# A windowed-attention block: scores issued two slots earlier, row maxima in pairs, short dense products placed inside long ones, and the four chunk pairs of a batch unrolled

**Profiler page.** One profiled execution on the slowest core, in us unless ns is written; L12 is line 12 of the kernel. 1 busy time (PEld: TensorE's weight loads), 2 busy tenths in 40 slices (PEclk: granted clock), 3 DMA queues, 4 the chain that ended last, 5 costly groups with the idle time before them and its releaser, 6 DMA issues.

```text
span 3995.2 us, 128731 instructions
## 1 busy us (share of the span) xinstructions
PE 3745.4 (94%) x45177; PEld 2455.0 (61%) x45177; DVE 2342.6 (59%) x7641; ACT 2432.2 (61%) x6842; POOL 1466.9 (37%) x4039
## 2 busy tenths in 40 slices
PE   8999999999999999999999999999999999999997
PEld 6666656666666666656656666666666666566664
DVE  4655655565565665656656555655656655565564
ACT  2666656666666666666666566665666666566564
POOL 3343433333333333333433333333333334334342
PEclk9999999999999999999999999999999999999998
DMA  4111111101111111101011111111111011111110
GB/s 148 44 33 34 44 40 34 45 34 34 51 34 34 38 34 45 37 31 44 34 40 44 34 34 50 34 34 45 33 40 44 31 37 34 43 41 34 34 44 22
DMA packets 103441, 162.03 MB, mean 41 GB/s; under 512 B 14081, under 2 KB 46849, under 8 KB 102738
## 3 DMA queue, kind: packets, MB, share of 16 engines
q1 hardware_dynamic: 102738, 153.05, 11.3%
HBM read 84.31 MB, written 34.64 MB: 30 GB/s over the span
## 4 chain that ended last, share of the span: by engine, by line
PE 80%; issue 9%; DVE 6%; ACT 4%; DVEq 0%; POOL 0%; ACTq 0%; DMA 0%; POOLq 0%; SPq 0%
PE d_bank L906 15%; PE d_bank L910 12%; PE pt_bank L990 11%; PE d_bank L914 11%; PE s_bank L938 9%; PE pv_bank L1019 8%; PE d_bank L917 3%; PE d_bank L924 3%; PE d_bank L899 3%; PE pv_bank L1022 2%; ACT probs L549 2%; DVE acc L789 2%; PE pt_bank L1000 1%; PE pt_bank L998 1%; ACT h2t L527 1%
## 5 line engine op out<-in xcount | busy, mean ns | idle before, releaser
L612 ACT ACTIVATE pts<-pt_bank 128x512 f32<-128x512 f32 (+1 forms) x1024 | 595.3, 581 | 1248.6 <-PE pt_bank L990 1226.3
L906 PE MATMUL d_bank<-ht,wqkv 128*128 128x256 f32 x4160 | 1047.6, 385 | 71.2 <-ACT qt L537 69.9
L549 ACT ACTIVATE probs<-probs,negm 128x272 f32<-128x272 f32 (+1 forms) x2050 | 1035.7, 507 | 38.7 <-DVE negm L756 37.0
L482 POOL TENSOR_SCALAR_AFFINE_SELECT pts<-pts 128x256 f32<-128x256 f32 x896 | 366.0, 408 | 1874.4 <-ACT pts L612 1874.4
L906 PEld LDWEIGHTS d_bank<-ht,wqkv 128*128 128x128 f32 x4160 | 741.8, 191 | 291.6 <-issue 122.4
L738 DVE COPY_PREDICATED s_bank<-beyond,s_bank 128x512 f32<-128x512 int8 x448 | 311.8, 696 | 954.5 <-PE s_bank L938 954.1
L756 DVE CUSTOM_DVE_ANT_0 probs<-s_bank,mask_none 128x272 f32<-128x272 f32 x1664 | 684.1, 434 | 78.7 <-issue 21.8
L990 PE MATMUL pt_bank<-ident,probs 128*128 128x128 f32 x3968 | 624.2, 279 | 75.7 <-ACT probs L549 42.3
L990 PEld LDWEIGHTS pt_bank<-ident,probs 128*128 128x128 f32 x3968 | 460.5, 141 | 359.1 <-issue 295.7
L484 POOL TENSOR_SCALAR_AFFINE_SELECT pts<-pts 128x256 f32<-128x256 f32 x1024 | 433.5, 423 | 282.0 <-ACT pts L612 282.0
L910 PE MATMUL d_bank<-wqkv,ht 128*128 128x512 f32 x1032 | 524.8, 611 | 0.8
(11 more groups left out here) (100 smaller groups left out, 3800.8 us busy)
## 6 DMA issues: line engine op xcount, KB each, us to landing
xin<-in_x SPq DMA_DIRECT2D x66, 512.0 KB, 4.4
x<-in_x SPq DMA_DIRECT2D x66, 512.0 KB, 3.6
out<-x SPq DMA_DIRECT2D x66, 512.0 KB, 2.8
kw<-kw SPq DMA_DIRECT2D x64, 512.0 KB, 3.5
gab<-scr_g SPq DMA_DIRECT2D x8, 512.0 KB, 4.9
wqkv<-in_w_qkv_t SPq DMA_DIRECT2D x1, 3072.0 KB, 19.5
wo<-in_wmod SPq DMA_DIRECT2D x1, 1024.0 KB, 5.7
x<-in_wmod SPq DMA_DIRECT2D x1, 1024.0 KB, 7.8
```

The lines of the kernel that those rows point to most:

```text
L482: pool.affine_select(out=pair[:, :, FAR, :], in_=pair[:, :, DIAG, :], compare_op=ALU.is_ge, fill=0.0, base=-1, pattern=[[0, 2], [-1, P]], ...
L549: act.activation(probs[:, h, lo:KEPT], probs[:, h, lo:KEPT], ACT.Exp, scale=-1.0, bias=negm[:, tile, h:h + 1], accum_out=sums[:, tile, h:h ...
L612: act.activation(pts[:, h:h + 2, lo:3, :], pt_bank[:, :].rearrange("p (a b n) -> p a b n", a=2, b=2)[:, :, lo - 1:2, :], ACT.Copy).then_in ...
L906: return pe.matmul(bk[:, gi * CH:(gi + 1) * CH], wqkv[:, k, col:col + P], ht[:, par, k, :], start=k == 0, stop=k == KD - 1)
```

**Old kernel.**

| | before |
|---|---|
| time, median of 3 runs | 3998.12 us (3994.3 to 4000.59) |
| profiled execution, its own time | 3997.03 us |
| its span in the profile | 3995.2 us |
| TensorE matmul (PE) busy | 3745.4 us, 94% |
| TensorE weight load (PEld) busy | 2455.0 us, 61% |
| VectorE (DVE) busy | 2342.6 us, 59% |
| ScalarE (ACT) busy | 2432.2 us, 61% |
| GpSimd (POOL) busy | 1466.9 us, 37% |
| chain that ended last | PE 80%, issue 9%, DVE 6%, ACT 4% |

**Reference program.**

```python
h = _layernorm(x) * (1 + ca) + sa
q, k, v = split(h @ w_qkv.T)                    # 16 heads of 32
st = einsum('bhcqd,bhckd->bhcqk', qc, kt) * scale     # 256 queries, 512 keys of the window
sg = einsum('bhcqd,bhkd->bhcqk', qc, kg) * scale      # 16 keys of the prefix
attn = softmax(concatenate([where(mg, sg, neg), where(mt, st, neg)]))
x = x + ga * (einsum(attn, vcat) @ w_out.T)
h = _layernorm(x) * (1 + cb) + sb
s = einsum('btd,dm->btm', h, Win) + bin_
g = einsum('btmh,mh->btm', relu(s[..., None] * W1 + b1), W2) + b2
x = x + gb * (einsum('btm,md->btd', g, Wout) + bout)
```

**Patch.** The scores of a group of four heads are issued two slots earlier (in slots 3, 7, ... for the group five slots ahead; before in slots 1, 5, ... for the group three slots ahead). The four row maxima of a group are taken in two pairs, in two neighbouring slots, and the exponentials run four slots ahead of the slot instead of two. The list of dense products is in another order, some are cut in two with a short product of the other bank between the halves, and the two banks have lists of their own. Layer norm 1 comes before layer norm 2 and has a buffer of its own for the normalized rows (`xn1`); the values product and the normalization by the row sums come two slots earlier in each group of eight. The relu and accumulate steps are spread over slots 0 to 6. The loop over a batch writes out its four pairs of chunks, where one pair's code was run twice before.

```diff
...
 
 
 
-DENSE = [("OP0", 4, 86), ("QK0", 8, 43), ("G", 1, 53), ("QK1", 8, 43), ("DN0", 1, 86), ("OP1", 4, 86), ("DN1", 1, 86),
-         ("V1", 4, 86), ("QK2", 8, 43), ("T2a", 1, 44), ("QK3", 8, 43), ("T2b", 1, 44), ("V2", 4, 86),
-         ("T1a", 1, 44), ("UP", 4, 43), ("T1b", 1, 44)]
-ORDER = [name for name, _, _ in DENSE]
-ATOMS = {name: atoms for name, atoms, _ in DENSE}
-PER_BANK = len(DENSE) // 2
+DENSE = [("OP0", 4, 86), ("QK0", 8, 43), ("QK1", 4, 43), ("G", 1, 53), ("QK1", 4, 43), ("OP1", 2, 86), ("DN0", 1, 86),
+         ("OP1", 2, 86), ("V1", 2, 86), ("DN1", 1, 86), ("V1", 2, 86), ("QK2", 4, 43), ("T1a", 1, 44), ("QK2", 4, 43),
+         ("V2", 2, 86), ("T1b", 1, 44), ("V2", 2, 86), ("QK3", 2, 43), ("T2a", 1, 44), ("QK3", 3, 43), ("T2b", 1, 44),
+         ("QK3", 3, 43), ("UP", 4, 43)]
+
+BANKS = (("OP0", "QK1", "DN0", "V1", "T1a", "V2", "T2a", "T2b"), ("QK0", "G", "OP1", "DN1", "QK2", "T1b", "QK3", "UP"))
+ORDER = [name for items in zip(*BANKS) for name in items]
+ATOMS = {name: sum(n for other, n, _ in DENSE if other == name) for name in ORDER}
+PER_BANK = len(BANKS[0])
 PRO = (5, 4)
 
 
 def attention_weight(i):
-    return {0: 44, 1: 103 + (33 if i % 8 == 1 else 195), 2: 44, 3: 0}[i % 4]
+    return {0: 44, 1: 33 if i % 8 == 1 else 0, 2: 44, 3: 103 + (195 if i % 8 == 3 else 0)}[i % 4]
 
 
 def share_out():
 
     total = sum(attention_weight(i) for i in range(SLOTS)) + sum(a * w for _, a, w in DENSE)
-    todo = [(name, atom, w) for name, atoms, w in DENSE for atom in range(atoms)]
+    todo, count = [], dict.fromkeys(ORDER, 0)
+    for name, atoms, w in DENSE:
+        for _ in range(atoms):
+            todo.append((name, count[name], w))
+            count[name] += 1
     slots, end, spent = [[] for _ in range(SLOTS)], {}, 0
     for i in range(SLOTS):
         spent += attention_weight(i)
...
     return table
 
 
-RELU_AT = [1 + j // 2 for j in range(8)]
+RELU_AT = [0, 1, 1, 2, 3, 4, 5, 5]
+ACC_AT = [1, 2, 2, 4, 4, 5, 6, 6]
 SUMS = ("OP0", "DN0", "OP1", "DN1")
+
+
+def aside(i):
+
+    return i + 1 if i % 4 == 3 and i < SLOTS - 1 else i
+
+
 ACT_SLOTS = at_slots(*((END[x], x) for x in ORDER if x[0] in "TQV"),
                      *((RELU_AT[j], f"U{j}") for j in range(8)))
-DVE_SLOTS = at_slots(*((8 * q + 6, f"I{q}") for q in range(QUADS)), *((8 * q + 6, f"N{q}") for q in range(QUADS)),
-                     *((END[x], x) for x in ("OP0", "G", "DN0", "OP1", "DN1", "UP")), (END["OP1"] + 2, "LN2"),
-                     (END["OP1"] + 5, "X2"), (END["OP1"] + 7, "LN1"), (END["T2b"] + 1, "X1"),
-                     *((RELU_AT[j] + 1, f"A{j}") for j in range(8)))
+DVE_SLOTS = at_slots(*((8 * q + 6, f"I{q}") for q in range(QUADS)), *((8 * q + 4, f"N{q}") for q in range(QUADS)),
+                     *((ACC_AT[j], f"A{j}") for j in range(8)),
+                     *((aside(END[x]), x) for x in ("OP0", "G", "DN0", "OP1", "DN1", "UP")),
+                     (9, "LN1"), (13, "X1"), (aside(END["OP1"] + 2), "LN2"), (aside(END["OP1"] + 5), "X2"))
 POOL_SLOTS = at_slots(*((8 * q + 6, f"K{q}") for q in range(QUADS)), *((END[x] + 1, x) for x in SUMS),
-                      (END["OP1"] + 3, "LN2"), (END["OP1"] + 8, "LN1"))
+                      (10, "LN1"), (END["OP1"] + 3, "LN2"))
 
 
 TURNS = []
...
         x2 = sb("x2", [P, 2, 2, D])
         tmp = sb("tmp", [P, 2, D])
         xn = sb("xn", [P, 2, D])
+        xn1 = sb("xn1", [P, 2, D])
         stats = sb("stats", [P, 2, 6])
         mv = sb("mv", [P, 2, 2])
         var = sb("var", [P, 2])
...
                 return 0 if self.first and self.k else 2
 
             def item(self, name, back=0):
-                i = ORDER.index(name)
-                return i % 2, self.n(PER_BANK, PRO[i % 2] + i // 2 - PER_BANK * back)
+                bk = 0 if name in BANKS[0] else 1
+                return bk, self.n(PER_BANK, PRO[bk] + BANKS[bk].index(name) - PER_BANK * back)
 
             def ready(self, name, back=0):
                 bk, v = self.item(name, back)
...
         def run(eng, step):
             with eng.Fori(0, NB) as b:
                 p0 = eng.snap(b * (CB // 2))
-                bases = {}
-                for k in range(2):
-                    step(Step(eng, p0, k, True, False, b, bases))
-                with eng.Fori(1, CB // 2 - 1) as i:
-                    p = eng.snap(p0 + i)
+                for pair in range(CB // 2):
+                    p = eng.snap(p0 + pair) if pair else p0
                     bases = {}
                     for k in range(2):
-                        step(Step(eng, p, k, False, False, b, bases))
-                p = eng.snap(p0 + (CB // 2 - 1))
-                bases = {}
-                for k in range(2):
-                    step(Step(eng, p, k, False, True, b, bases))
+                        step(Step(eng, p, k, pair == 0, pair == CB // 2 - 1, b, bases))
 
         mod_bufs = [
             wo[:, :, :],
...
                 def value(v):
                     return sp.to_reg(v)
 
-                scored = value(s.n(GROUPS, 1))
+                scored = value(s.n(GROUPS, 3))
                 normalized = value(s.n(4, 2))
                 rows2 = sp.snap((s.p * 2 + (s.k + 2)) % NC * CH)
                 summed, rows_out = value(s.n(4, 4 + CREDIT_ADD)), sp.snap((s.p * 2 + (s.k + NC - 2)) % NC * CH)
...
                         split(s, i // 2)
                     for name in POOL_SLOTS.get(i, ()):
                         if name in ("LN1", "LN2"):
-                            norm((s, 3 if name == "LN1" else 2))
+                            norm((s, 2 if name == "LN1" else 3))
                         elif name[0] == "K":
                             pack(s, int(name[1]))
                         else:
...
                 modulate(d_bank[1 - half], ht[:, 1, :, :], half, SA, CA, 1, dense_free[1 - half])
             act.wait_ge(setup_dve, SETUP_DVE)
             opening = Step(act, 0, 0, True, False, 0, {})
-            for i in range(2):
+            for i in range(4):
                 exp(opening, i)
 
             def tail(s, m):
...
                 for i in range(SLOTS):
                     if i % 2 == 0:
                         evac(s, i // 2)
-                    exp(s, i + 2)
+                    exp(s, i + 4)
                     if i % 8 == 1:
                         tail(s, i // 8)
                     for name in ACT_SLOTS.get(i, ()):
...
                 dve.wait_ge(ln_dve, so_far(7))
                 dve.tensor_scalar(rs[:, 0, :].bitcast(I32), shifted[:, :], -1.0, float(RSQRT_MAGIC), ALU.mult, ALU.add).then_inc(ln_dve, 1)
 
-            def normalized(ln, src, *read):
+            def normalized(ln, dst, src, *read):
                 dve.wait_ge(ln_pool, norm_val(ln, LN_POOL, LN_POOL))
                 for wait in read:
                     dve.wait_ge(*wait)
                 for t in range(2):
-                    dve.tensor_scalar(xn[:, t, :], src[:, t, :], mv[:, t, 0:1], rs[:, 6, t:t + 1],
+                    dve.tensor_scalar(dst[:, t, :], src[:, t, :], mv[:, t, 0:1], rs[:, 6, t:t + 1],
                                       ALU.subtract, ALU.mult).then_inc(xn_ready, 1)
 
             chained(dve.memset(gt[M:M + 1, :], 1.0))
...
                 chained(dve.tensor_scalar(a, a, 0.25, None, ALU.max))
                 chained(dve.scalar_tensor_tensor(out=g, in0=b, scalar=-1.0, in1=a, op0=ALU.add, op1=ALU.mult))
             assert n[0] == SETUP_GATES
-            normalized(0, xin[:, 0, :, :])
+            normalized(0, xn, xin[:, 0, :, :])
 
             for v in (3, 4):
                 dve.wait_ge(setup_pe, 2 + v)
...
             for half in range(2):
                 rows = slice(half * M, (half + 1) * M)
                 chained(dve.tensor_copy(fold[rows, :], ident[rows, rows]))
-            normalized(1, xin[:, 1, :, :], (dense_ready[1], 1))
+            normalized(1, xn, xin[:, 1, :, :], (dense_ready[1], 1))
 
             dve.wait_ge(w_loaded, 16 * W_LOADS)
             dve.wait_ge(wqkv_loaded, 16)
...
                                          accum_out=negm[:, tile, h:h + 1]).then_inc(m_ready, 1)
 
             opening = Step(dve, 0, 0, True, False, 0, {})
-            for i in range(3):
+            for i in range(6):
                 rowmax(opening, i)
 
             def inverse(s, q):
...
                 o_par = (s.k + 1) % 2
                 if name == "LN1":
                     dve.wait_ge(x_loaded[s.k], s.base(16) + 32)
-                    stats_of((s, 3), xin[:, s.k, :, :])
+                    stats_of((s, 2), xin[:, s.k, :, :])
                 elif name == "LN2":
                     dve.wait_ge(add_done, s.n(4, SUMS.index("OP1") + 1 + CREDIT_ADD))
-                    stats_of((s, 2), x2[:, o_par, :, :])
+                    stats_of((s, 3), x2[:, o_par, :, :])
                 elif name == "X1":
-                    normalized((s, 3), xin[:, s.k, :, :], s.ready("T2b"))
+                    normalized((s, 2), xn1, xin[:, s.k, :, :], s.ready("OP0"))
```

(30 more changed lines are left out.)

**After the run.** The kernel now needs 3.3% less time.

| | before | after |
|---|---|---|
| time, median | 3998.37 us (4 runs, 3994.3 to 4000.59) | 3864.13 us (4 runs, 3863.42 to 3865.95) |
| ratio | | 0.9666, 95% interval 0.9649 to 0.9683 |
| span of the profiled execution | 3995.2 us | 3861.8 us |
| PE busy, share of the span | 3745.4 us, 94% | 3715.6 us, 96% |
| span less PE busy | 249.8 us | 146.2 us |

The change takes 134 us, 3.3%, off the time. The page of the changed kernel: the span, the busy times (busy us, share of the span, instructions) and the shares of the chain that ended last.

A forecast was written before the change was run, and what follows sets the result against it. The prediction took TensorE, busy in 94% of the span, as the bound. Data waits (171.4 us) and issue waits (11.5 us) going saves 183 us, giving 3815 us; with 25 us allowed back it forecast 3840 us, range 3795 to 3950.

The forecast's parts named there:

- the waits for data: TensorE's waits for the query projection's copy, row maxima and exponentials (69.9, 59.8, 41.7 us): all vanish, saving 171.4 us.
- the 69.9 us of the query projection: Projection waiting for ScalarE to empty its bank: four products of the other bank put between would remove this wait.
- banks handed over after only two long products: Several places in the new product order: waits for taking sums out would come back, allowed at 25 us.
- The jumps: Issue waits where the loop jumps, 31.8 us: only seven batch turns of 2.9 us stay, saving 11.5 us.
- TensorE's own work: TensorE's work, busy in 94% of the span before: stays as it was, so no saving counted.
- The way to the slower side: Four bank hand-overs per chunk each wait 1 us: 256 us against 183 saved, about 4070 us; chance of slower 0.11.

**Why the prediction was right, and where its sum was off.**

The prediction said 3840 us with a range of 3795 to 3950 us; the time is 3864.13 us. The direction and the main mechanism hold (the waits for data go), but that the sum came out near is in part luck: several mis-sized terms offset each other. By the runs, 169.5 us of waits for data, 32 us of jumps and some 20 us of TensorE's busy time went and 82.7 us of a new wait came, which makes about 139 us (an estimate) for a measured 134 us; the prediction had 171, 12, none and 25 us.

**The main cause of the measured gain is the lead of the attention work**: scores issued two slots earlier, and with them maxima, exponentials and values. With the old lead put back and all else as changed, the kernel took 4007.73 us, 143.6 us more than the changed kernel, so without the lead nothing of the gain is left. Counted from the kernel before, the lead is worth less, but still the most of the three parts: the kernel before takes 3998 us, with its loop written out 3966.55 us, with the new lead besides (and the layer norms' new order, which no run undid alone) 3890.51 us, and with the new list of products 3864.13 us; these steps are 32, 76 and 26 us. The maxima in pairs are a small part of it: with one maximum a slot and the same lead it took 3870.12 us, 6 us more.

**TensorE's waits for data went, as predicted.** In the kernel before, TensorE waited 69.9 us for the copy of the query projection, 59.8 us for maxima and 41.7 us for exponentials; of these 171.4 us, 1.9 us are left.

**The credit was shared out wrongly among the parts.** The prediction gave the new list of products the 69.9 us of the query projection. With the old list put back beside the new lead the kernel took 3890.51 us, so the list, with its banks and the spread relu steps, is worth 26 us there. Without the lead the list and what goes with it do harm: with the new list, the new layer norm order, the spread relu steps and the old lead it took 4007.73 us, where the kernel before with nothing but its loop written out took 3966.55 us. The parts' worths do not add up: undone one at a time, lead, loop and list cost 144, 40 and 26 us, together 210, for a gain of 134.

**The hand-over that waits is one that the prediction did not see.** It allowed 25 us for banks handed over after only two long products. None of those shows a wait. What waits is the feed-forward up product, which the new list puts right behind the last key projection in the same bank: 1.3 us in each chunk, 82.7 us in all. This is the term that failed. With one product of the other bank put between the two, the wait shrank to 0.36 us a chunk and the kernel took 3786.4 us, 77.7 us less. The list of banks in the diff shows the pair; reading each neighbouring pair of products for its bank would have found it.

**The jumps were taken for too little.** The prediction counted the idle time of 15 issue waits (TensorE idle at a jump of the loop, waiting for nothing that the profile shows) less seven of 2.9 us and credited 11.5 us. Writing out the loop is worth 32.4 us in the kernel before (3998.91 to 3966.55 us) and 39.9 us in the changed one (3903.98 to 3864.13 us): 4 to 5 us for each of 8 inner jumps. Two things were missed. The 31.8 us of issue waits were not alike: in the kernel before, the eight inner jumps wait 2.5 to 2.9 us and the seven batch turns (the outer loop's jumps) 1.3 to 1.5 us, so about 22 of the 31.8 us were the inner jumps', and the total hid it. And behind most of the inner jumps, six of eight in the kernel before, TensorE's clock is down for some microseconds: in the changed kernel with the loop put back, the stretch of 3 us after a pause of 2.98 us had a granted clock of 0.62 of full speed, a mean of the two levels 1.2 and 2.4 GHz, and four products of the output projection took 3.04 us where they take 1.72 us elsewhere. The Trainium skill, "TensorE: Matmul & The Clock Gate", section "What's actually happening", says that a clock gate halves the array's clock according to how busy it has been; the trace agrees on the half, with a granted clock of 0.50 in the stretches behind such pauses. On the pause itself the Trainium skill, "Runtime: NRT & Kernel Launch", section "Instruction fetch mechanics", says that a taken branch to a page of code that is not at hand forces a fetch before work goes on. The traces agree in that the issue waits stand at the jumps and go with them; that they are fetches no run here shows.

**A wait costs more than the profile lists.** The prediction took TensorE's own work as unchanged. Its instructions are (45177 and 45209 products), but its busy time fell from 3745.4 to 3715.6 us: 29.8 of the 133.4 us by which the span shrank are in no wait. About 10 us of this go with the jumps and their slower clock: writing out the loop of the kernel before, and nothing else, brought its busy time from 3745.4 to 3735.7 us. For the other 20 us the traces show one way, though no run shows that it is all of it. The product ahead of a wait counts as busy until its modelled end, and the one behind it starts without overlap. Ahead of the up product's wait, two records of the key projection count as busy for 0.60 us, where two such take 0.43 us from start to the next start elsewhere (1695.54 to 1695.97 us in the same trace); behind it, four records of the up product take 1.05 us to the next start (1645.84 to 1646.89 us), where the same four, without a wait in the kernel with the product between, take 0.96 us (1730.51 to 1731.47 us). Likewise, with the product put between, the listed wait was 60 us less, and the busy time was 9.1 us less too (3715.6 to 3706.5 us). The Trainium skill, "TensorE: Matmul & The Clock Gate", section "Step-by-step: what each phase is for", says that the drain of one product is hidden behind the fill of the next only when they follow on each other; the trace agrees in direction.

**The way to the slower side did not come.** It needed four hand-overs a chunk that wait 1 us each; there is one, of 1.3 us.

What stays open: why the new list does harm under the old lead. Its waits there are for ScalarE's copies of the tails (42.7 us) and of the values (20.2 us) and for exponentials (28.4 us), but no run undid these one at a time.

**What to carry to other kernels.**

Where every engine has a fixed order and the busiest one stops briefly many times, give the chain between the engines more lead first: here two slots of 32 decided the result, and a better order of the other work paid only with that lead. After any reordering, go through the list of products pair by pair and mark which neighbours share a PSUM bank. Also look at what the copying engine does ahead of the copy. Count a jump of a hot loop as its pause plus the time at half clock that may follow, from the length of whole iterations with and without one, not from the wait list.

**What the runs showed of the hardware that was not expected.**

The clock of TensorE fell after single pauses of a few microseconds in a kernel that is otherwise busy for 96% of its span. At a batch turn of the changed kernel, with a pause of 2.56 us ahead of it, the granted clock was 0.50, so 1.2 GHz, over 4.4 us, and full again in the stretch from 1482 us on:

```profile
1474.60:1479.00 4.40, 4.40 (x9) 2.23 (x10) 0.90 (x5) 1.66 (x6) 0.41 (x1) 0.50 0.02 6
1482.00:1500.00 18.00, 18.00 (x251) 12.01 (x250) 13.75 (x48) 10.55 (x37) 6.66 (x20) 1.00 0.33 93
```

But the length of the pause does not decide it. At the eight inner jumps of the kernel before, the pauses are 2.45 to 2.92 us long; behind six of them the clock fell to 0.50, behind two it stayed at 1.00. Two of these jumps, the first with a pause of 2.85 us and the second with one of 2.88 us, each with TensorE's next products and the 4 us behind the pause:

```profile
793.06 0.65 PE L990 MATMUL pt_bank<-ident,probs 128*128 128x128 f32 x4 [2.85 <-issue]
793.55 1.88 PE L914 MATMUL d_bank<-wo,ot 128*128 128x512 f32 x4
1763.21 0.65 PE L990 MATMUL pt_bank<-ident,probs 128*128 128x128 f32 x4 [2.88 <-issue]
1763.70 3.47 PE L914 MATMUL d_bank<-wo,ot 128*128 128x512 f32 x4
```

```profile
793.06:797.06 4.00, 4.00 (x48) 2.33 (x49) 0.77 (x3) 2.87 (x8) 0.77 (x2) 1.00 0.03 8
1763.21:1767.21 4.00, 4.00 (x10) 1.84 (x11) 0.26 (x2) 1.60 (x5) 0.77 (x2) 0.58 0.03 8
```

The chunk with the first of these jumps took 63.24 us, that with the second 64.97 us, where a chunk without a jump takes 60.23 us. So the pause accounts for about 3 us and the half clock for 1.7 us more. The four products behind the pause are the same and last 3.47 instead of 1.88 us, and the wait list shows nothing of it. Behind the batch turns of the kernel before, with pauses of 1.3 to 1.5 us, the clock stayed at 1.00 for the next 5 us. What decides whether the clock falls at a given jump, these runs do not show.
